# Values of odd head units in the upper 16 rows of their quarter, and an output projection over two full units

## The diff under test

The values of a head and their mask column now lie in rows of 17 with one more mask column ahead of the first head. Heads of an even unit (0 and 2) are weighed with the 17 columns "dimensions, mask". Heads of an odd unit (1 and 3) are weighed with 32 columns that end in their dimensions: the mask column lands in row 15 of the quarter and the dimensions in rows 16 to 31. Two shuffles spread the two kinds of sums, two predicated copies over the upper rows merge odd units beside even ones (of the sums in zb, of the values in aT), and Ln, Exp, the product and the projection then work on two full units of 112 columns instead of four half-empty ones.

```diff
--- before.py
+++ after.py
@@ constants
+    upper = np.repeat((row[:, None] % 32 >= DK).astype(np.int32), 2 * S, axis=1)
@@ after rows of shared_tiles
+def dims_of(v):
+
+    return v[:, 1:NH * VW + 1].rearrange("p (h d) -> p h d", h=NH)[:, :, 0:DK]
+
+
+def weighed(v, h):
+
+    first, last = (h * VW + 1, (h + 1) * VW + 1) if h // 4 % 2 == 0 else ((h + 1) * VW - 2 * DK, (h + 1) * VW)
+    return v[:, first:last]
@@ attention_phase
-    wo = sb("wo", [128, UNITS, E])
+    wo = sb("wo", [128, UNITS // 2, E])
+    upper = sb("upper", [128, 2, S], I32)
...
-    V = [m.att["V0"], sb("V1", [128, 2, CHUNKS, NH, VW])]
+    V = [m.att["V0"], sb("V1", [128, 2, CHUNKS, NH * VW + 1])]
...
-    zb = sb("zb", [128, W])
-    lz = sb("lz", [128, W])
-    rz = sb("rz", [128, W])
-    aN = sb("aN", [128, W])
+    zb = [sb(f"zb{i}", [128, 2, S]) for i in range(2)]
+    lz = sb("lz", [128, 2, S])
+    rz = sb("rz", [128, 2, S])
+    aN = sb("aN", [128, 2, S])
+    by_unit = aT[:, :].rearrange("p (w r s) -> p w r s", w=2, r=2)
@@ tensor, weigh
                 for i in range(4):
-                    mm = pe.matmul(pv_bank[32 * i:32 * i + VW, u * S:(u + 1) * S], V[k][:, j, c, u * 4 + i, :], PT[(j * SLOTS + slot) % RING][:, i * S:(i + 1) * S],
+                    v = weighed(V[k][:, j, c, :], u * 4 + i)
+                    mm = pe.matmul(pv_bank[32 * i:32 * i + v.shape[1], u * S:(u + 1) * S], v, PT[(j * SLOTS + slot) % RING][:, i * S:(i + 1) * S],
                                    start=(c == 0), stop=(c == CHUNKS - 1), skip_group_check=True)
@@ tensor, slot 7
-                                for u in range(UNITS):
-                                    mm = pe.matmul(misc[0:S, 0:E], aN[:, u * S:(u + 1) * S], wo[:, u, :], start=(u == 0), stop=(u == UNITS - 1))
+                                for w in range(2):
+                                    mm = pe.matmul(misc[0:S, 0:E], aN[:, w, :], wo[:, w, :], start=(w == 0), stop=(w == 1))
@@ vector, slot 3 and slot 6
-                            dve.stream_shuffle(zb[:, :], aT[:, :], [DK] * 32).then_inc(s["zb_done"], 1)
+                            for r in range(2):
+                                dve.stream_shuffle(zb[r][:, :, :], by_unit[:, :, r, :], [DK - r] * 32).then_inc(s["zb_done"], 1)
+                            dve.wait_ge(s["zb_done"], b * 4 - 2)
+                            apart(dve, m)
+                            dve.copy_predicated(zb[0][:, :, :], upper[:, :, :], zb[1][:, :, :]).then_inc(s["zb_done"], 1)
+                            dve.copy_predicated(by_unit[:, :, 0, :], upper[:, :, :], by_unit[:, :, 1, :]).then_inc(s["zb_done"], 1)
                         if there(b - 1, B) and slot == 6:
                             dve.wait_ge(s["rz_done"], b)
                             after(dve, s["wo_ps"], b - 1)
-                            dve.tensor_tensor(aN[:, :], aT[:, :], rz[:, :], ALU.mult).then_inc(s["aN_done"], 1)
+                            dve.wait_ge(s["zb_done"], b * 4)
+                            dve.tensor_tensor(aN[:, :, :], by_unit[:, :, 0, :], rz[:, :, :], ALU.mult).then_inc(s["aN_done"], 1)
@@ scalar, slots 4 and 5
-                                act.wait_ge(s["zb_done"], b)
-                                act.activation(lz[:, :], zb[:, :], ACT.Ln).then_inc(s["lz_done"], 1)
+                                act.wait_ge(s["zb_done"], b * 4 - 1)
+                                act.activation(lz[:, :, :], zb[0][:, :, :], ACT.Ln).then_inc(s["lz_done"], 1)
...
-                                act.activation(rz[:, :], lz[:, :], ACT.Exp, scale=-1.0).then_inc(s["rz_done"], 1)
+                                act.activation(rz[:, :, :], lz[:, :, :], ACT.Exp, scale=-1.0).then_inc(s["rz_done"], 1)
@@ laid_out
-    wo = np.zeros((4, 32, UNITS, E), np.float32)
-    wo[:, 0:DK] = a["L0_xattn_Wo"].reshape(UNITS, 4, DK, E).transpose(1, 2, 0, 3)
+    wo = a["L0_xattn_Wo"].reshape(UNITS // 2, 2, 4, DK, E).transpose(2, 1, 3, 0, 4)
```

More of the change, by code:

```diff
@@ L68, in constants @@
     own_batch = (batch_of[:, None] == np.arange(FT)[None, :] // S).astype(f)
+    upper = np.repeat((row[:, None] % 32 >= DK).astype(np.int32), 2 * S, axis=1)
     own_rows = np.repeat((row[:, None] % LR == np.arange(LR)[None, :]).astype(f)[:, :, None], E // LR, axis=2)
-    return {"c_own_batch": own_batch, "c_own_rows": own_rows, "c_vmask": vmask, "c_ident": ident, "c_masks": np.ascontiguousarray(masks), "c_keep": keep.reshape(128, SEG * S)}
+    return {"c_upper": upper.reshape(128, 2, S), "c_own_batch": own_batch, "c_own_rows": own_rows, "c_vmask": vmask, "c_ident": ident, "c_masks": np.ascontiguousarray(masks), "c_keep": keep.reshape(128, SEG * S)}
 def after(eng, sem, value):
@@ L172, in shared_tiles @@
         + [(f"xp{k}{i}", [128, KE, GT], F32R) for k in range(2) for i in range(2)],
-        [("KS00", [SHIFT_ROW + 1, NH, SC], BF16), ("QS00", [SHIFT_ROW + 1, NH, S], BF16), ("V0", [128, 2, CHUNKS, NH, VW], F32)])
+        [("KS00", [SHIFT_ROW + 1, NH, SC], BF16), ("QS00", [SHIFT_ROW + 1, NH, S], BF16), ("V0", [128, 2, CHUNKS, NH * VW + 1], F32)])
     m.gla = {**g1, **g2}
@@ L297, in values @@
         act.wait_ge(s["v_ps"], i + 1)
-        act.activation(t["V0"][:, 0, i, :, 0:DK], out[:, 0:E].rearrange("p (h d) -> p h d", h=NH), ACT.Identity, scale=t["vmask"][:, i:i + 1]).then_inc(s["v_sb"], 1)
+        act.activation(dims_of(t["V0"][:, 0, i, :]), out[:, 0:E].rearrange("p (h d) -> p h d", h=NH), ACT.Identity, scale=t["vmask"][:, i:i + 1]).then_inc(s["v_sb"], 1)
     if g == 15:
@@ L830, in attention_phase @@
     N = PAIRS
-    NW = 7 * 16
+    NW = 8 * 16
     def pieces(p, j):
@@ L864, in _ @@
             sp.dma_start(wo[:, :, :], io["Wo_units"]).then_inc(s["w_here"], 16)
+            sp.dma_start(upper[:, :, :], io["c_upper"]).then_inc(s["w_here"], 16)
             sp.wait_ge(s["ones_done"], 2)
@@ L1054, in _ @@
                     for c in range(CHUNKS):
-                        dve.tensor_copy(V[k][:, j, c, :, DK:DK + 1], vmask[:, c:c + 1].to_broadcast([128, NH, 1]))
+                        dve.tensor_copy(V[k][:, j, c, 0:NH * VW + 1:VW], vmask[:, c:c + 1].to_broadcast([128, NH + 1]))
             def step(p, half, k):
@@ L1162, in step @@
                                 after(act, s["pv_ps"], (q - 3) * SLOTS)
-                                act.activation(V[nk if j == 0 else k][:, 1 - j, i, :, 0:DK], pj[:, 0:E].rearrange("p (h d) -> p h d", h=NH), ACT.Identity, scale=vmask[:, i:i + 1]).then_inc(s["v_sb"], 1)
+                                act.activation(dims_of(V[nk if j == 0 else k][:, 1 - j, i, :]), pj[:, 0:E].rearrange("p (h d) -> p h d", h=NH), ACT.Identity, scale=vmask[:, i:i + 1]).then_inc(s["v_sb"], 1)
             steps(act, -1, 2, N - 4, N + 1, step)
@@ L1626, in laid_out @@
         "ctxT": a["ctx_512"].reshape(B * SC, C).T, "Wk": a["L0_xattn_Wk"][:, by_dim], "Wv": a["L0_xattn_Wv"], "Wq": a["L0_xattn_Wq"][:, by_dim],
-        "Wo_units": wo.reshape(128, UNITS, E), "bk": a["L0_xattn_bk"][by_dim].reshape(KE, 128).T, "bq": a["L0_xattn_bq"][by_dim].reshape(KE, 128).T,
+        "Wo_units": wo.reshape(128, UNITS // 2, E), "bk": a["L0_xattn_bk"][by_dim].reshape(KE, 128).T, "bq": a["L0_xattn_bq"][by_dim].reshape(KE, 128).T,
     })
```

## The computation

```python
qh = (q @ Wq + bq).reshape(B, LQ, HEADS, D_K).transpose(0, 2, 1, 3)
kh = (k @ Wk + bk).reshape(B, LKV, HEADS, D_K).transpose(0, 2, 1, 3)
vh = (v @ Wv + bv).reshape(B, LKV, HEADS, D_K).transpose(0, 2, 1, 3)
scores = jnp.einsum('bhqd,bhkd->bhqk', qh, kh) * scale
attn = jax.nn.softmax(scores, axis=-1)
out = jnp.einsum('bhqk,bhkd->bhqd', attn, vh)
concat = out.transpose(0, 2, 1, 3).reshape(B, LQ, D_MODEL)
return concat @ Wo + bo
```

## Where the time went without the edit

| | before |
|---|---|
| median of 3 runs | 1101.99 us (1101.46 to 1105.13) |
| the profiled execution's own time | 1099.81 us |
| its span in the trace | 1098.0 us |
| granted TensorE clock, mean | 0.954 of full speed |
| stretch 440 to 840 us (cross attention): TensorE busy | 374.01 us |
| the same stretch: VectorE busy | 277.95 us |
| the same stretch: ScalarE busy | 273.32 us |
| the same stretch: GpSimd busy | 204.52 us |
| the same stretch: TensorE's matmul queue waits for row maxima by VectorE (loads / matmuls) | 25.9 us / 7.4 us |
| the same stretch: granted TensorE clock | 1.00 |

### Profiler output for the unedited kernel

How to read it: one execution, slowest core, us unless ns; L and a number is a source line. 1 busy time by engine, 2 the same in 40 slices (tenths; PEclk the granted TensorE clock), 3 DMA queues, 4 the chain that set the end, 5 groups by cost and what they waited for, 6 DMA issues and landing times. The chain is left out here.

```text
span 1098.0 us, 28115 instructions
## 1 busy us (share of the span) xinstructions
PE 933.6 (85%) x9336; PEld 768.3 (70%) x9336; DVE 800.9 (73%) x1526; ACT 578.1 (53%) x1188; POOL 599.3 (55%) x665
## 2 busy tenths in 40 slices
PE   3588888888663899999999999999884799999996
PEld 2577777778552677777777777777663588888886
DVE  3588888888747776677767777767663878888885
ACT  1566665755321566776666767666663223333332
POOL 4767668766657655556555566655301544333343
PEclk9699999999985999999999999999997799999998
DMA  4110101100134776676766676666521100000001
GB/s 130 34 27 18 34 17 33 33 17 17 35 86 121 174 178 151 170 177 154 177 161 157 164 178 164 162 164 168 140 49 54 47 5 22 22 21 20 19 19 34
DMA packets 84132, 97.54 MB, mean 89 GB/s; under 512 B 33074, under 2 KB 77172, under 8 KB 80884
## 3 DMA queue, kind: packets, MB, share of 16 engines
q1 hardware_dynamic: 84068, 96.73, 34.8%
HBM read 68.67 MB, written 27.87 MB: 88 GB/s over the span
## 5 line engine op out<-in xcount | busy, mean ns | idle before, releaser
L1122 ACT ACTIVATE PT<-bank 128x448 f32<-128x448 f32 x384 | 206.8, 550 | 142.1 <-PE bank L1006 138.8
L1088 DVE TENSOR_REDUCE nm<-bank 112x1 bf16<-112x375 f32 (+1 forms) x352 | 246.8, 723 | 33.4 <-PE bank L993 32.1
L993 PE MATMUL bank<-KS,QS 126*112 126x375 bf16 x512 | 148.2, 343 | 18.8 <-DVE nm L1088 11.0
L1006 PE MATMUL bank<-QS,KS 127*128 127x112 bf16 x1536 | 139.2, 213 | 7.0 <-DMA QS<-mT 4.5
L1518 POOL TENSOR_TENSOR hT<-h,hT 128x448 fp32r<-128x448 f32 x64 | 79.2, 1271 | 103.7 <-DVE hT L123 103.7
L123 POOL CAST kp<-kf 128x375 bf16<-128x375 f32 x64 | 45.7, 715 | 153.5 <-ACT kf L1157 139.4
L1006 PEld LDWEIGHTS bank<-QS,KS 127*128 127x128 bf16 x1536 | 98.1, 98 | 42.2 <-ACT PT L1122 8.4
L130 PEld LDWEIGHTS bank<-w,hT 128*112 128x112 f32 x768 | 92.0, 175 | 12.5 <-issue 6.0
L130 PE MATMUL bank<-w,hT 128*112 128x256 f32 x768 | 96.8, 281 | 3.3 <-POOL hT L1518 3.1
L971 PE MATMUL bank<-PT,V 128*17 128x112 f32 x3072 | 98.7, 261 | 0.3 <-ACT aT L1127 0.2
L130 PE MATMUL bank<-xp,w 128*128 128x448 f32 x384 | 92.3, 376 | 1.0 <-DVE w L1444 1.0
(11 more groups left out here) (180 smaller groups left out, 2084.2 us busy)
## 6 DMA issues: line engine op xcount, KB each, us to landing
k_parts<-kp SPq DMA_DIRECT2D x32, 562.5 KB, 4.9
KS<-k_parts SPq DMA_DIRECT2D x32, 562.5 KB, 5.4
KS<-k_parts SPq DMA_DIRECT2D x32, 375.0 KB, 6.1
ctxr<-in_ctxT SPq DMA_DIRECT2D x32, 187.5 KB, 4.5
KS<-k_parts SPq DMA_DIRECT2D x32, 187.5 KB, 6.2
q_parts<-qp SPq DMA_DIRECT2D x16, 336.0 KB, 3.6
QS<-q_parts SPq DMA_DIRECT2D x32, 168.0 KB, 5.7
xT<-in_xT SPq DMA_DIRECT2D x16, 224.0 KB, 2.9
```

Source lines behind the costliest of these rows:

```text
L993: mm = pe.matmul(mx_bank[bank_of(g, h - first)][0:S, 0:SC], QS[kk][jj][0:SHIFT_ROW, h, :], KS[kk][jj][0:SHIFT_ROW, h, :], start=True, stop ...
L1006: mm = pe.matmul(st_bank[slot % 2][:, i * S:(i + 1) * S], KS[k][j][:, u * 4 + i, CHUNK[c]:CHUNK[c] + 128], QS[k][j][:, u * 4 + i, :], star ...
L1088: dve.tensor_reduce(nm[:, first:first + n], src, AX.X, ALU.max, negate=True).then_inc(s["max_done"], 1)
L1122: act.activation(PT[(j * SLOTS + slot) % RING][:, :], st_bank[slot % 2][:, 0:W], ACT.Exp).then_inc(s["pt_done"], 1)
```

## Forecast, written ahead of the run

The prediction took VectorE (slots 3 to 5) and TensorE (slots 6 to 8) as alternating bounds in each of 32 sequences; -0.99 + 0.95 + 0.05 gave about 0 us a sequence, so 1101 us, range 1088 to 1111 us.

## Timing with the edit

Change in run time: +4.5%.

| | before | after |
|---|---|---|
| median | 1103.13 us (1101.46 to 1105.13, 4 runs) | 1152.05 us (1144.75 to 1161.04, 4 runs) |
| ratio to before | | 1.0446, 95% interval 1.0367 to 1.0526 |
| profiled execution, its span | 1099.81 us, 1098.0 us | 1154.34 us, 1152.6 us |
| granted TensorE clock, mean of the span | 0.954 | 0.921 |

What follows compares the result with a forecast made beforehand.

Steps and rivals of the forecast that it cites:

- the predicted 0.95: Cross attention, slots 3 to 5: added VectorE work delays the reductions, TensorE's last row scores and slot 6 by 0.95 us a sequence.
- In slots 6 to 8 TensorE is the bound: Cross attention: eight projection instructions take 1.98 us on TensorE while VectorE stands idle 3.28 us until they end.
- its saving of 0.99 us: Slots 6 to 8: half of the projection removed on TensorE's path, 1.98 / 2 = 0.99 us a sequence.
- In slots 3 to 5 VectorE is the bound: Cross attention: shuffle, subtraction and reductions follow without a gap, and TensorE's last group of row scores waits for VectorE.
- 0.80 us for the copies: VectorE, ahead of the reductions of slots 3 to 5: two predicated copies of 224 columns, about 0.40 us each.
- 0.15 us for the rest: VectorE, ahead of the reductions: two half shuffles for one, 0.05 us more, and a wait for itself, 0.1 us.
- The loads of 32 columns for 17: Odd units on TensorE: wider loads, mostly running under matmuls, add 0.05 us a sequence.
- The shorter product comes behind the last reduction and gives nothing back: VectorE, behind the last reduction: the shorter product saves no time on the path.
- the halved Ln and Exp: Slots 6 to 8: halved Ln and Exp save time only on engines that are not the bound there.
- about 0 a sequence: Cross attention, whole period: -0.99 + 0.95 + 0.05 us, so the time stays near 1102 us.
- slack that hides the delay: Slack between engines hides half of VectorE's delay: gain 0.5 x 32 = 16 us, ending at 1086 us.
- exposed loads: Slow side: the wider loads of odd units fully exposed, 0.25 us a sequence, giving 1110 us.

## Looking back

### Why the prediction was wrong

The main cause: VectorE's longer slot 3 delays TensorE in slot 5 by 1.6 us a sequence and not by the predicted 0.95, and in 22 of 31 periods TensorE's granted clock then falls from 1.00 to 0.50 for about 3.4 us, which the prediction didn't have at all. The kernel takes 1152.05 us for 1103.13 before. The loss splits by runs: with half of the projection alone the kernel took 1076.09 us (-26.6 us); with the whole change and two idle matmuls in the wait, whose result nobody reads and which keep the clock at 1.00, it took 1123.51 us, so the delay alone costs 1123.5 - 1076.1 = 47.4 us; and the fallen clock costs the rest, 1152.05 - 1123.5 = 28.5 us. The sum is -26.6 + 47.4 + 28.5 = +49.3 us. Each part is good to some 2 us, by which the kernel before differed beside these runs. By the period of one sequence in the traces it is 14.86 + 1.61 - 0.86 + 1.44 = 17.05 us, where 17.05 to 17.18 us were measured: the delay is that of the kernel with two idle matmuls (4.27 us on average from the first shuffle to the queries' projection, for 2.66 before), and the fall adds 0.15 us ahead of that projection and 1.29 us behind it. For the 22 periods with the fall that gives 22 x 1.44 = 32 us, where the medians give 28.5 and the two profiled spans (1152.6 and 1122.8 us) 29.8.

Point by point:

- "In slots 6 to 8 TensorE is the bound" was right, and its saving of 0.99 us was on the path, but too large: eight instructions take 1.98 us and four take 1.12, which is 0.86 us. With half of the projection alone each period was 0.86 us shorter.
- "In slots 3 to 5 VectorE is the bound" was right too, and so was the place where the delay comes out, the last groups of row scores: TensorE waits 0.75 and 1.02, or 0.46 and 1.14 us there.
- The size of that delay, 0.95 us, was the term that failed first; 1.61 us were measured. Two shuffles and the wait took 0.87 us to the start of the first copy, where the one shuffle took 0.55 us to the start of the reduction; that is +0.32. Each predicated copy costs 0.31 us from start to start where GpSimd is idle: in the last sequences of the kernel after both took 0.41 us. These three give 0.93 us. That this is near the prediction's figure is luck: it had 0.80 us for the copies and 0.15 us for the rest, and 0.62 and 0.32 us were measured. But in the bulk of the kernel the second copy takes 0.70 or 1.06 us in turn, 0.88 us on average, or 0.47 us over its 0.41. The rest of the 1.61 us lies in the first copy (0.53 to 0.55 us in every other sequence) and in the subtraction behind the copies (0.62 or 0.73 us for 0.55). GpSimd is at work beside the second copy, as the first of these timelines of the kernel after shows; in the second it is idle:

```profile
645.89 0.90 POOL L1232 TENSOR_TENSOR kp<-kr,kp 128x375 bf16<-128x375 f32 x1
646.76 0.88 POOL L1202 TENSOR_TENSOR xres<-x,b_rows 112x256 f32 x1
```

```profile
869.34 0.42 DVE L1094 COPY_PREDICATED zb<-upper,zb 128x224 f32<-128x224 int32 x1
869.65 0.41 DVE L1095 COPY_PREDICATED aT<-upper,aT 128x224 f32<-128x224 int32 x1
```

  The second copy that began at 646.01 us took 1.06 us and ended at 647.07, 0.28 us behind GpSimd's instruction that ended at 646.79. So it is in all 28 sequences in which the copy takes 0.70 or 1.06 us: GpSimd was at work when it began, and it ended 0.26 to 0.28 us behind GpSimd's instruction. At 856 us and later, where the keys of later sequences are no longer prepared and GpSimd is idle beside it, the same instruction took 0.41 us four times; and 0.40 us when it was moved to slot 6, where GpSimd is idle too. The 0.40 us of the prediction came from copies that read their data from a PSUM bank. The Trainium skill, "SBUF — State Buffer", section "Who interferes with whom", states that a VectorE instruction with two SBUF inputs contends with a GpSimd instruction that reads SBUF. The trace agrees: both copies read mask and data from SBUF, and the second took 0.41 us without GpSimd and 0.70 or 1.06 us beside it. A row whose data came from PSUM couldn't show this.
- The loads of 32 columns for 17, put at 0.05 us a sequence, cost next to nothing: a group of 24 weighing matmuls takes 0.78 us with 32 columns and 0.77 with 17.
- "The shorter product comes behind the last reduction and gives nothing back" held; so did the halved Ln and Exp.
- The sum, "about 0 a sequence", left out the clock. It took for granted that a TensorE that waits a microsecond longer does its other work as fast as before. In the traces the clock stood at 1.00 in the stretch from 440 to 740 us before, and after it fell to 0.50 (1.2 GHz) at the end of the waits in all 18 sequences begun there. What follows the wait then took 5.06 us from the queries' projection to the residual sum where it takes 3.77 us at the full clock: 1.29 us. The Trainium skill, "TensorE: Matmul & The Clock Gate", Part 1, says that the throttled state is the default and that activity releases it; the run with two idle matmuls agrees, as mere activity in the wait brought the clock back to 1.00 and the queries' projection from 1.71 to 1.02 us. The delay is needed for the fall: with half of the projection and no longer wait the clock was 1.00. It doesn't suffice in each sequence: with the delay and the projection at its old eight instructions the clock fell in 7 of 18 sequences, and in the last nine periods of the kernel after it didn't fall, with waits of the same length in the first of them. What else decides is open.
- The named ways to another end were slack that hides the delay (1086 us) and exposed loads (1110 us). Neither came. No slack hid the delay. The lower bound of the range, 1088 us, did not even hold the first of these ways. The prediction named no way by which the wait would cost more than its length, so the range of 1088 to 1111 us had no room for the outcome.
- That the trade is close to even with a delay of about the predicted size was right: with the second copy moved behind the last row maxima, the delay was 0.77 us, below the predicted 0.95, the clock 1.00, and the kernel took 1098.88 us, 0.9968 of before (0.9947 to 0.9989).

### What to carry to other kernels

Before work is taken off one engine and put on another, find the slot in which the receiving engine ends a wait, and put the new instructions behind that wait: here moving one copy, of 0.40 us without GpSimd beside it, from slot 3 to slot 6 took 53 us off, part of it the clock's, and TensorE's part of the period there stayed at 3.79 us for 3.77. Where a wait of TensorE grows, look at the granted clock behind it, and count the slowed work as a cost of its own. Price a VectorE instruction from a row with the same memories and with the same neighbour on GpSimd, not by its columns alone.

### What the runs showed of the hardware that was not expected

- TensorE's clock fell to half at the end of two waits of 0.75 and 1.02 us, or 0.46 and 1.14 us, in a stretch where it was otherwise busy. The Trainium skill, "TensorE: Matmul & The Clock Gate", section "HAM oscillation", ties the fall to idle gaps longer than any of these; here the measurement decides, and two waits of 1.6 to 1.8 us together were enough in 22 of 31 periods. One wait of up to 1.14 us, with the second copy moved to slot 6, was never followed by the lower level. With the longer projection a last wait of 1.01 us was followed by it and one of 1.14 us was not.
- A VectorE copy of 224 columns with two SBUF inputs took 0.41 us alone and 0.70 or 1.06 us beside GpSimd, and in each of these 28 cases it ended 0.26 to 0.28 us behind GpSimd's instruction.
- A loop of TensorE's program that was slightly longer (9400 matmuls in all, for 9336) doubled the instruction packets from 36 to 72 and stopped TensorE 6 to 7 us in every fourth sequence. Where exactly the limit lies was not measured.
